# Narrowing of a one-hot matrix spread over two experts, and the rank loads moved behind the third expert's loads

## The diff under test

GpSimd narrows only the first pair of batches ahead of the split for expert 1. Pairs 1 to 3 follow that split, and pairs 4 to 7 follow the split for expert 2. TensorE waits in each expert for the pairs it has reached. SyncE issues the rank loads, which still wait for all eight casts, after the loads of expert 2 instead of ahead of them.

```diff
         stage_f(0)
         stage_f(1)
+        stage_f(2)
         load_ranks()
-        with sp.Fori(2, NE) as e:
+        with sp.Fori(3, NE) as e:
             stage_f(e)
...
         def stage_f(e):
             if is_known(e) and e == 0:
                 pool.wait_ge(hot_ready, NP)
-                for i in range(NP):
-                    narrow_hot(i)
+                narrow_hot(0)
             if not (is_known(e) and e == NE - 1):
                 split_w1(e + 1)
-
-        rounds(pool, NE, stage_f, tail=1)
+            if is_known(e) and e < 2:
+                for i in range(1, 4) if e == 0 else range(4, NP):
+                    narrow_hot(i)
+
+        stage_f(0)
+        stage_f(1)
+        with pool.Fori(2, NE - 1) as e:
+            stage_f(e)
+        stage_f(NE - 1)
...
             if is_known(i) and i == 0:
-                pe.wait_ge(hotb_ready, NP)
+                pe.wait_ge(hotb_ready, 1)
+            else:
+                pe.wait_ge(hotb_ready, i + 1)
             need(pe, y_ready, KD * i)
```

## What the kernel has to compute

```python
x = x + tanh(g_xattn[0]) * attention(layernorm(x), ctx, Wq, bq, Wk, bk, Wv, bv, Wo, bo)
z = layernorm(x)                                     # 16 x 128 x 256, f32
scores = softmax(einsum('bsd,ed->bse', z, router_w)) # 8 experts
gate_vals, sel_idx = top_k(scores transposed, 33)    # per batch and expert
tokens = z[b, sel_idx]
h = gelu(einsum('becd,edh->bech', tokens, w1) + b1)  # 256 -> 1024
y = einsum('bech,ehd->becd', h, w2) + b2             # 1024 -> 256
out = x + tanh(g_ffn[0]) * scatter_add(y * gate_vals, sel_idx)
```

## The kernel as it stood

| what | value |
|---|---|
| time, median of 3 runs | 407.96 us (405.58 to 409.21) |
| the profiled execution: its time, its span | 409.09 us, 407.3 us |
| PE busy, share of the span | 379.3 us, 93% |
| DVE, ACT, POOL busy | 74%, 64%, 45% |
| chain that ended last | PE 73%, DVE 12%, ACT 7%, issue 4%, DMA 2% |
| load of 1,024 KB of `w1raw`, issue to landing, median of 8 | 5.0 us |
| PE's waits between 185 and 345 us, summed | 1.2 us, one wait |

### Profiler output for the unedited kernel

The page is one execution under the profiler, slowest core; times in us unless marked ns, Lnnn a source line. Parts: engine busy times, 40 slices in busy tenths (PEclk is TensorE's granted clock), DMA queues, the critical chain, the costliest instruction groups (busy, mean ns, idle before and its releaser), DMA issues.

```text
span 407.3 us, 10993 instructions
## 1 busy us (share of the span) xinstructions
PE 379.3 (93%) x3788; PEld 362.2 (89%) x3788; DVE 302.6 (74%) x689; ACT 259.4 (64%) x478; POOL 182.2 (45%) x164
## 2 busy tenths in 40 slices
PE   5899978999999998779899999999999999999996
PEld 4799977888988887459899999999999999999896
DVE  5699977899889888687937649293764829389586
ACT  4488977888888889998515445251544525152595
POOL 1456676877877877668350311305040130500044
PEclk9989995899999999999999999999999999999999
DMA  7647899666757580102058531404132140300023
GB/s 220 210 143 226 257 263 260 159 165 186 193 161 203 148 287 28 41 6 103 4 171 171 183 103 38 168 0 147 59 103 103 44 162 0 103 2 1 6 87 118
DMA packets 44101, 51.21 MB, mean 126 GB/s; under 512 B 3655, under 2 KB 37925, under 8 KB 44069
## 3 DMA queue, kind: packets, MB, share of 16 engines
q1 hardware_dynamic: 42980, 49.74, 41.8%
q10 hardware_dynamic: 1088, 1.05, 0.9%
HBM read 36.95 MB, written 8.45 MB: 111 GB/s over the span
## 4 chain that ended last, share of the span: by engine, by line
PE 73%; DVE 12%; ACT 7%; issue 4%; DMA 2%; POOL 1%; DVEq 0%; SPq 0%; ACTq 0%; POOLq 0%
PE ps L1428 19%; PE ps L1432 18%; PE ps L1430 18%; DVE mneg L1088 5%; PE ps L1505 3%; PE ps L1707 2%; PE ps L1791 2%; PE ps L1447 2%; PE ps L1543 1%; PE ps L1544 1%; PE ps L1697 1%; ACT x2n L862 1%; PE ps L1606 1%; DVE o L1166 1%; ACT p L815 1%
## 5 line engine op out<-in xcount | busy, mean ns | idle before, releaser
L666 POOL TENSOR_TENSOR w_lo<-w1raw,w_hi 128x2048 fp32r<-128x2048 f32 x7 | 36.6, 5229 | 119.4 <-ACT w_hi L896 119.4
L639 POOL TENSOR_TENSOR p_lo<-p,p_hi 128x512 f16<-128x512 f32 x64 | 74.3, 1167 | 22.3 <-ACT p_hi L823 21.8
L958 ACT ACTIVATE h<-ps,const_t 128x528 f32<-128x528 f32 x64 | 44.8, 700 | 39.0 <-PE ps L1432 35.2
L1428 PE MATMUL ps<-xs_hi,w_hi 128*128 128x264 f32 x256 | 52.5, 284 | 1.5 <-ACT h L958 1.2
L1428 PE MATMUL ps<-h_hi,w_hi 128*128 128x264 f32 x256 | 52.9, 288 | 0.0
L1432 PE MATMUL ps<-xs_hi,w_lo 128*128 128x264 f32 x256 | 52.6, 284 | 0.0
L1430 PE MATMUL ps<-xs_lo,w_hi 128*128 128x264 f32 x256 | 52.5, 284 | 0.0
L1430 PE MATMUL ps<-h_lo,w_hi 128*128 128x264 f32 x256 | 52.2, 285 | 0.0
L1432 PE MATMUL ps<-h_hi,w_lo 128*128 128x264 f32 x256 | 52.1, 285 | 0.0
L901 ACT ACTIVATE w_hi<-w2raw 128x2048 fp32r<-128x2048 f32 x7 | 13.4, 1920 | 58.4 <-PE ps L1432 58.4
L1396 DVE TENSOR_SCALAR xsel<-ps,const_t 128x528 f32 (+1 forms) x16 | 12.3, 768 | 48.1 <-PE ps L1432 48.0
(11 more groups left out here) (205 smaller groups left out, 1040.8 us busy)
## 6 DMA issues: line engine op xcount, KB each, us to landing
w1raw<-in_L_ffn_w_dram SPq DMA_DIRECT2D x8, 1024.0 KB, 5.0
w2raw<-in_L_ffn_w_dram SPq DMA_DIRECT2D x8, 1024.0 KB, 5.1
vring<-vparts SPq DMA_DIRECT2D x8, 400.0 KB, 3.4
qk_scratch<-qparts SPq DMA_DIRECT2D x16, 192.0 KB, 2.4
qk_scratch<-kparts SPq DMA_DIRECT2D x16, 192.0 KB, 2.5
qst<-qk_scratch SPq DMA_DIRECT2D x16, 192.0 KB, 3.0
kst<-qk_scratch SPq DMA_DIRECT2D x16, 192.0 KB, 3.5
hot_t<-rank_rows SPq DMA_DIRECT2D x8, 264.0 KB
```

Source lines behind the costliest of these rows:

```text
L639: pool.tensor_tensor(p_lo[r][:, heads, :], p32[:, g], p_hi[r][:, heads, :], ALU.subtract).then_inc(plo_ready, 1)
L666: pool.tensor_tensor(w1_lo[:], w1raw[:], f32(w1_hi[:]), ALU.subtract).then_inc(w1lo_ready, W1_PIECES)
L958: act.activation(h32[m % 2][:], ps[:, 2 * (m % 2):2 * (m % 2) + 2, 0:HALF], ACT.Gelu, bias=b1_col(e, m)).then_inc(gelu_done, 1)
L1428: pe.matmul(outs[j], hi, rhs_hi[j], start=first, stop=False)
```

## A guess before measuring

The prediction took TensorE to bound the expert stage. It set 1.3 us won in expert 0 against some 1.2 us of waiting at expert 3, net -0.1 us, and forecast 407.9 us, range 405.4 to 410.2.

## Timing with the edit

The changed kernel is slower: 411.25 us in the median of 20 runs (408.38 to 414.24) against 407.71 us of the kernel before (405.12 to 410.04, 20 runs). The profiled execution of the changed kernel took 413.94 us, which is among the slower of its 20 runs, with a span of 412.1 us against 407.3.

A forecast was written before the change was run, and what follows sets the result against it.

The forecast's parts named there:

- The wait of 1.2 us in expert 0 goes, worth 1.3 us.: Expert 0's first layer: with one cast left there, TensorE's 1.22 us wait goes; with small gaps, 1.3 us won.
- The rank loads lose their place and start near 236.0 us.: Behind expert 2's loads: the rank loads wait for the last cast, after GpSimd's split and four casts, near 236.0 us.
- Eight rank loads issue in 13 us, to 249.0 us.: Load queue before expert 3: issuing eight rank loads takes 13 us, to 249.0 us, with expert 3's first weight behind.
- The weight lands 5.5 us after the last rank issue, at 254.5 us.: Expert 3's first weight: estimated to land 5.5 us after the rank loads' issue, at 254.5 us; alone, 5.0 us.
- TensorE waits 1.2 us.: Start of expert 3: weight ready at 261.0 us, wanted at 259.85 us, so TensorE waits some 1.2 us.
- The loss at expert 3 is the wait alone.: Expert 3: only TensorE's wait of some 1.2 us was counted as loss, with no term for a slower clock.
- the slower case with a wait of 6 us: Expert 3: weight lands 10.3 us after the rank loads, TensorE waits about 6 us, 412.6 us; no separate chance given.
- +1.2 - 1.3 us: Whole kernel: 1.2 us wait at expert 3 against 1.3 us won in expert 0, net -0.1 us.
- the 1% that was given 0.91: Whole kernel: time within 1% of the kernel before, chance 0.91; slower by over 1% had 0.05.

## Looking back

### Why the prediction was wrong

The main cause of the slowdown: the four late casts kept the rank loads waiting until 235.6 us, the first weight of expert 3 was queued behind those loads, and TensorE lost 6.1 us at expert 3, 3.2 us waiting for that weight and 2.9 us at half clock after the wait. With the weight issued ahead of the rank loads, expert 3 fell from 29.82 to 23.72 us and the ratio to the kernel before from 1.0096 to 0.9984; with the four casts done earlier and the queue order kept, to 23.72 us and 0.9971.

- *The wait of 1.2 us in expert 0 goes, worth 1.3 us.* It went: 1.5 us by the trace. VectorE's subtraction, 1.01 us beside the casts, took 0.71 us without them, and the casts fell from 0.83 to 0.63 us each. With the rank loads moved alone and all casts in their old place, the wait of 1.22 us stayed.
- *The rank loads lose their place and start near 236.0 us.* They started at 235.6 us. The split took 5.26 us instead of 4.60, which the shorter casts made up for.
- *Eight rank loads issue in 13 us, to 249.0 us.* They took 10.5 us, to 246.1 us.
- *The weight lands 5.5 us after the last rank issue, at 254.5 us.* This step failed. It landed 10.3 us after the last rank issue, near 256.4 us, and 10.0 us after its own issue. The prediction had seen the same 10.3 us in the kernel before and put the excess over the usual 5.0 us down to another weight ahead in the queue. That was a misreading: in the kernel before, the other weight had landed at 210.3 us, before the late one was even issued (218.8 us). In the changed kernel no such weight was in flight either: expert 2's second weight had been issued at 226.9 us, and the DMA engines were idle from 232.0 to 235.6 us. From its own issue the weight landed in 10.0 us here, 9.9 us in the kernel before, 9.6 us with the rank loads moved alone and 10.0 us with the casts done earlier, but in 4.9 us when it was issued ahead of the rank loads. The second weight that follows in the queue isn't the reason: with the casts done earlier it was issued at 250.3 us, when the first had landed. The end of a load's issue isn't the end of its transfer. By the packets of the changed kernel's trace, 743 of the rank loads' 2,112 KB had not begun to move when the weight was issued at 246.4 us; their last packet ended at 253.6 us, and only 20 KB of the weight had begun to move by 250.0 us. So the weight's data came behind what was left of the rank loads. The Trainium skill, page "DMA: Bandwidth & Descriptors", section "Queues, rings and completion order", says that each DMA engine consumes the descriptors of a ring in their order. The trace agrees: 10.0 us behind the rank loads, 4.9 us ahead of them.
- *TensorE waits 1.2 us.* It waited 3.2 us: the weight was 2 us later than estimated, 4.8 us by its landing less 2.9 us by the shorter issue of the rank loads.
- *The loss at expert 3 is the wait alone.* This step failed too: the clock was put at nothing, also in the slower case with a wait of 6 us. The granted clock was 0.50, that is 1.2 GHz, from 263.2 to 269.0 us, and cost another 2.9 us. In the kernel before, the wait of 1.22 us in expert 0 had been followed by a clock of 1.00 (197.2 to 202.0 us), so the rows gave no reason for such a term at the wait of 1.2 us that was forecast. The real wait was 3.2 us long, and the clock fell with it. With the wait filled by matmuls that nobody reads, the clock stayed at 1.00 and expert 3 took 2.9 us less in the profile; the ratio fell to 1.0045 (1.001 to 1.0081), an interval that still overlaps that of the changed kernel (1.0071 to 1.012). The Trainium skill, page "TensorE: Matmul & The Clock Gate", section "HAM oscillation — how this bites in real kernels", describes waits for DMAs after which the next matmuls start at the lower clock. The trace agrees, with 26 matmuls in 5.8 us; in a second profile of the changed kernel the clock fell only when TensorE had worked again for more than a microsecond.

So the sum was +3.2 + 2.9 - 1.5 us and not +1.2 - 1.3 us, the terms counted from expert 0's first matmul. The prediction's bound on the slower side, a landing 10.3 us after the last rank issue, had the right landing delay, and was taken for the unlikely case. That its 412.6 us comes near the measured time is in part luck: it counts a wait of 6 us at full clock, where 3.2 us of waiting and 2.9 us of slow matmuls were seen. The time, 411.25 us, lies above the range of 405.4 to 410.2 us; the ratio is at the edge of the 1% that was given 0.91.

### What to carry to other kernels

Moving work off a busy engine to a later place also moves everything that waits for it: follow each semaphore of the moved work to its last waiter, here a group of loads with a weight behind it in the same queue. Price a load behind others from the landing time of a load in the same position (10.0 us here), not from its landing time alone (5.0 us). And price a wait of a few microseconds on TensorE at more than its length, since the clock may fall with it: waits of 3.2 and 3.6 us cost another 2.9 and 1.8 us here, one of 1.22 us nothing more.

### What the runs showed of the hardware

The rank loads move slowly: in the profile of the changed kernel 174 GB/s from 240.0 to 246.4 us with DMA engines 81% busy, while the stretch from 253.0 to 256.4 us, nearly all of it the two weights behind them, reached 346 GB/s. The clock did not always fall during the wait. In one profile of the changed kernel, after a wait of 3.2 us, it was already 0.50 when TensorE resumed. In the other, after 3.6 us, it was 1.00 until TensorE had worked again for more than a microsecond, and then fell to 0.50 while the engine was fully busy.
